# Two input loads of a cross-attention kernel moved from ScalarE's DMA queue to SyncE's

## The diff under test

SyncE issues the load of the other keys' weights behind the second piece of columns, and the load of the query behind the fourth. ScalarE's queue keeps the first heads' weights alone. Semaphores, sizes and everybody's waits are as before.

```diff
             for i in range(len(C_CUT)):
                 columns_load(i)
+                if i == 1:
+                    sp.dma_start(keys_sb[:], keys_in).then_inc(keys_landed, 16)
+                if i == 3:
+                    sp.dma_start(query_sb[:], query_in).then_inc(query_landed, 16)
             sp.dma_start(values_sb[:], values_in).then_inc(values_landed, 16)
             for h in range(3):
                 rows_load(h)
@@
         def _(act):
             act.dma_start(first_sb[:], first_in).then_inc(first_landed, 16)
-            act.dma_start(keys_sb[:], keys_in).then_inc(keys_landed, 16)
-            act.dma_start(query_sb[:], query_in).then_inc(query_landed, 16)
 
             act.wait_ge(dve_init, 1)
```

## What the kernel has to compute

```python
text_ehs, ip_ehs = ctx[:, :-4], ctx[:, -4:]
q   = heads(x @ W_q)
k_t = heads(text_ehs @ W_k);  v_t = heads(text_ehs @ W_v)
probs_t  = softmax(q @ k_t.T * Dh ** -0.5)
text_out = probs_t @ v_t
k_ip = heads(ip_ehs @ W_k_ip);  v_ip = heads(ip_ehs @ W_v_ip)
qsem = l2norm(probs_t @ text_ehs)
fused = q @ k_ip.T * Dh ** -0.5 + 0.5 * (qsem @ l2norm(ip_ehs).T)
probs_ip = softmax(fused) * spatial_mask
out = (text_out + probs_ip @ v_ip) @ W_out + b_out + x
```

## The kernel as it stood

| | before |
|---|---|
| median of 3 executions | 146.69 us (146.46 to 146.82) |
| the profiled execution's own time | 147.09 us |
| its span, slowest core | 145.3 us (cores: 143.9 to 145.3) |
| TensorE busy (PE) | 138.2 us, 95% |
| VectorE, ScalarE, GpSimd busy | 93.9, 88.9, 53.5 us |
| the DMA queue issued by SyncE (q1) | 5150 packets, 5.71 MB |
| the DMA queue issued by ScalarE (q10) | 528 packets, 0.44 MB |
| DMA rate in the first six slices of 3.6 us | 81, 177, 262, 269, 284, 38 GB/s |
| granted clock of TensorE, 40 slices | 9 tenths or more in all but the last |

### Profiler output for the unedited kernel

The page is one execution under the profiler, slowest core; times in us unless marked ns, Lnnn a source line. Parts: engine busy times, 40 slices in busy tenths (PEclk is TensorE's granted clock), DMA queues, the critical chain, the costliest instruction groups (busy, mean ns, idle before and its releaser), DMA issues.

```text
span 145.3 us, 3198 instructions; the slowest of 8 cores (143.9 to 145.3 us)
## 1 busy us (share of the span) xinstructions
PE 138.2 (95%) x1283; PEld 107.8 (74%) x1283; DVE 93.9 (65%) x176; ACT 88.9 (61%) x178; POOL 53.5 (37%) x63
## 2 busy tenths in 40 slices
PE   7989979999999899999999999999999999999982
PEld 7886667775777577787787787778778888888761
DVE  0025896599786888976785885867867744062652
ACT  3033659980396696875866867858849855740240
POOL 5802696542006061073251440630710710628110
PEclk9999999999999999999999999999999999999997
DMA  4898810066700000000000000000000000000000
GB/s 81 177 262 269 284 38 18 0 164 167 219 2 2 5 0 0 5 2 0 5 0 0 5 0 0 0 5 0 0 5 0 2 5 0 0 5 0 0 2 23
DMA packets 5693, 6.35 MB, mean 44 GB/s; under 512 B 1427, under 2 KB 5086, under 8 KB 5678
## 3 DMA queue, kind: packets, MB, share of 16 engines
q1 hardware_dynamic: 5150, 5.71, 14.3%
q10 hardware_dynamic: 528, 0.44, 1.4%
HBM read 4.69 MB, written 0.08 MB: 33 GB/s over the span
## 4 chain that ended last, share of the span: by engine, by line
PE 77%; DVE 11%; DMA 4%; ACT 3%; issue 2%; SPq 0%; DVEq 0%
PE val_ps L1039 22%; PE val_ps L1040 19%; PE val_ps L1042 18%; DVE mx L741 5%; DMA cT_raw<-in_ctxT 4%; PE sc_ps L1007 4%; PE val_ps L899 3%; PE max_ps L973 3%; DVE p_lo L313 2%; PE sc_ps L899 2%; PE max_ps L919 1%; ACT aug L573 1%; DVE aug L668 1%; DVE k_stack L684 1%; PE val_ps L982 1%
## 5 line engine op out<-in xcount | busy, mean ns | idle before, releaser
L1039 PE MATMUL val_ps<-aug,p_hi 128*128 128x269 f16 (+1 forms) x260 | 71.8, 279 | 0.6 <-DVE p_lo L313 0.5
L1040 PE MATMUL val_ps<-aug,p_hi 128*128 128x269 f16 (+1 forms) x260 | 71.4, 278 | 0.0
L1042 PE MATMUL val_ps<-aug,p_lo 128*128 128x269 f16 x240 | 66.7, 278 | 0.0
L593 ACT ACTIVATE p<-sc_ps 128x1024 f32<-128x1024 f32 (+1 forms) x40 | 34.9, 872 | 14.6 <-PE sc_ps L1007 14.6
L741 DVE TENSOR_REDUCE mx<-max_ps 128x2 f32<-128x1024 f32 (+2 forms) x30 | 33.9, 1131 | 13.6 <-PE max_ps L973 8.6
L595 ACT ACTIVATE p_hi<-sc_ps 128x1024 f16<-128x1024 f32 (+1 forms) x40 | 34.9, 873 | 0.0
L319 POOL COPY aug<-v_parts 128x208 f16<-128x208 f16 (+2 forms) x21 | 11.5, 549 | 59.5 <-PE val_ps L1040 59.5
L1039 PEld LDWEIGHTS val_ps<-aug,p_hi 128*128 128x128 f16 (+1 forms) x260 | 25.3, 97 | 7.9 <-issue 1.1
L1040 PEld LDWEIGHTS val_ps<-aug,p_hi 128*128 128x128 f16 (+1 forms) x260 | 25.5, 98 | 3.8
L1042 PEld LDWEIGHTS val_ps<-aug,p_lo 128*128 128x128 f16 x240 | 23.4, 98 | 4.2
L313 DVE TENSOR_TENSOR p_lo<-p,p_hi 128x1024 f16<-128x1024 f32 x20 | 24.5, 1226 | 2.4 <-ACT p_hi L595 2.1
(11 more groups left out here) (135 smaller groups left out, 138.2 us busy)
## 6 DMA issues: line engine op xcount, KB each, us to landing
c_rows<-in_ctx SPq DMA_DIRECT2D x3, 512.0 KB, 10.9
cT_raw<-in_ctxT SPq DMA_DIRECT2D x4, 208.0 KB, 7.0
k_stack<-k_hi SPq DMA_DIRECT2D x8, 103.8 KB, 2.4
image_sb<-in_image SPq DMA_DIRECT2D x1, 536.5 KB, 4.7
cT_raw<-in_ctxT SPq DMA_DIRECT2D x1, 416.0 KB, 8.3
k_stack<-k_lo SPq DMA_DIRECT2D x4, 103.8 KB, 2.4
cT_raw<-in_ctxT SPq DMA_DIRECT2D x1, 349.0 KB, 8.6
values_sb<-in_values SPq DMA_DIRECT2D x1, 228.0 KB, 10.2
```

Source lines behind the costliest of these rows:

```text
L593: nc.scalar.activation(p_32[0:n, :, s0:s0 + k, :].rearrange("p a s q -> p a (s q)"), src, ACT.Exp, bias=P_SHIFT, scale=S_SCALE)
L1039: nc.tensor.matmul(acc, hi, x_hi, start=(s == 0), stop=False)
L1040: last = nc.tensor.matmul(acc, hi, x_lo, start=False, stop=(s == NT - 1))
L1042: nc.tensor.matmul(acc, p_lo[:, par, a, s, :], x_hi, start=False, stop=False)
```

## Measured

Change in run time: -0.36%.

The changed kernel takes 146.28 us (median of 22 executions) against 146.77 us for the kernel before on the same chips (22 executions). The ratio is 0.9964, with a 95% interval of 0.9956 to 0.9972, so the change makes it 0.36% or about 0.5 us faster. Executions in which cores of a die ran at a clearly lower granted clock are left out of this ratio and of all that follow.

What follows compares the result with a forecast made beforehand. TensorE, busy from about 22 us to the end (95%), was taken as the bound, so an early gain should last nearly whole. Removed 0.64, added 0 to 0.2: 146.69 - 0.6 = 146.1 us, range 145.4 to 146.9.

Steps and rivals of the forecast that it cites:

- The mechanism that it named: Early loads: 308 KB of keys' weights and query move beside the second column chunk; an estimated 1.7 us of traffic leaves.
- The wait that can go is 0.64 us, since the filler stands ahead of the piece: TensorE's filler ends at 7.08 us, second chunk's products start at 7.72; chunk lands before 7.08, only 0.64 us can go.
- The keys come in time: Keys' weights land 0.7 us behind the second column chunk, before 7.8 us, and are wanted at 8.05.
- The query has room: Query load took 7.5 us before and is used at 11.46 us, which was said to leave it room.
- The last columns and the rows still come in time: Last columns land near 13.6 us, are used at 14.80 and wanted at 14.2 after the change; margins just hold.
- The way to the other side: Last columns and rows land 1.1 us later, fourth chunk's keys and ScalarE's copy wait: 147.3 us; chance of slower 0.13.

## Afterwards

### Why the prediction was right in size, and where its steps held or missed

The forecast was 146.1 us, 0.6 us faster, with the range 145.4 to 146.9. Measured were 146.28 us, 0.5 us faster (ratio 0.9964, interval 0.9956 to 0.9972). The mechanism that it named, a wait for the second piece of columns that two other loads prolong, is the one that the runs show. The close agreement in size is partly luck, since the start that it took as a floor and the room that it gave the query were both wrong, to opposite sides.

**The main cause.** The keys' weights and the query (308 KB) no longer move beside the second piece of columns, which TensorE waits for early in the prologue. Until that piece had landed, ScalarE's queue had moved 0.23 to 0.34 MB before and 0.04 MB after. The piece lands at 4.4 to 6.1 us instead of 5.3 to 7.7 (means 5.2 and 6.7), and TensorE's waits for it, 0.48 to 0.80 us in four of eight cores, are gone. As the rest of every core from the first value product on is 113.6 to 113.8 us in both kernels, what the latest core has gained by then it keeps. The latest start on the query went from 11.87 to 10.96 us in the profiled executions. That is more than the 0.5 us of the medians, since the two profiled executions were 0.9 us apart (147.09 and 146.16 us): that of before was 0.3 us above its median, that of after 0.1 us below.

**What the runs show of the cause.** It is the order in which the DMA engines serve the loads, the second piece first and the keys right behind it, and not the number of queues:
- With both loads on SyncE's queue but ahead of the piece, the piece landed at 7.2 to 8.2 us and the kernel was 1.2% slower than before (interval 0.7 to 1.6%, from two executions of 147.61 and 149.09 us; in the longer one the clock of the latest core had fallen as well).
- With both on ScalarE's queue but issued 1.5 us later, the piece landed as early as in the change (4.4 to 5.7 us), yet the keys landed at 8.6 to 9.6 us, TensorE waited for them by 1.2 to 2.9 us, and the kernel was 1.3% slower (0.9 to 1.7%).
- With only the keys moved, the query took their place beside the piece (it landed at 5.2 to 6.8 us), the piece landed at 6.6 us in the mean, and the time was 0.2% above that of before. With only the query moved the piece landed at 6.1 us and the ratio was 1.0020 (0.9994 to 1.0046). The two halves of the change do not add up to the whole. With one of them moved, ScalarE's queue still carried 0.13 MB (the keys) or 0.18 MB (the query) before the piece had landed. That the same holds in the executions that were not profiled is not shown, and with the query alone moved these scatter from 146.26 to 148.31 us.

These landings agree with what the Trainium skill's page "DMA: Bandwidth & Descriptors", section "Queues, rings and completion order", states: each DMA engine takes turns between the queues that have work for it, a packet from each, and takes the descriptors of one queue in their order. By that rule a load on a second queue shares as soon as its packets are there: too early for the piece when it is issued at 1.2 us, and beside SyncE's backlog instead of ahead of it when it is issued at 2.7. The traces agree in that packets of both queues move in the same microsecond (in core 4 of before, from 4 to 5 us, 163 of SyncE's queue and 105 of ScalarE's); the single turns are not seen in them.

**The wait that can go is 0.64 us, since the filler stands ahead of the piece.** The wait went and the direction held, but the step was read from one core, and its limit was too strict. In cores 1, 2, 5 and 7 of before there was no such wait, and cores 1 and 5 started on the piece at 6.08 and 5.88 us. After the change all eight cores started before 7.08 us, at 5.99 to 6.89; the core from which the step was read started 1.09 us earlier than before, and not 0.64. What sets the start after the change also differs by core, and the filler is only a part of it. The timeline of core 2 after:

```profile
6.03 1.04 PE L1099 MATMUL max_ps<-ones_sb 128*128 128x128 f32 x4
6.88 0.90 PE L901 MATMUL sc_ps<-cT_raw,wk_stack 128*128 128x208 f32 x4
```

and of core 7:

```profile
5.55 0.61 PE L1099 MATMUL max_ps<-ones_sb 128*128 128x128 f32 x4
5.99 0.87 PE L901 MATMUL sc_ps<-cT_raw,wk_stack 128*128 128x208 f32 x4
```

The same four records of filler take 1.04 and 0.61 us, and the first piece's records 1.61 and 1.08, although the profile gives a granted clock of 1.00, its full level of 2.4 GHz, for both cores from 4 to 8 us. So some cores do their first products at little more than half the pace, and these (cores 2 and 6, from 6.9 us) are now among the latest. But the first record of the clock in the trace stands at 6.92 us in core 2 and at 5.06 us in core 7, about where each of them turns to the faster pace, and ahead of its first record the column reads 1.00 without a measurement. The prediction had taken 7.08 us, the end of a slow filler, as the floor for all. The Trainium skill's page "TensorE: Matmul & The Clock Gate", section "Part 1: The HAM clock gate (the "warmup" mystery)", says that the engine begins at the lower of its two clocks and that the number of slow first matmuls varies from run to run; that agrees with the two durations and with the two first records, but no record here names a lower clock for these products. Without the filler the changed kernel took 145.88 us in a single execution, which points to a few tenths more but proves nothing.

**The keys come in time.** Held by a hair. They were forecast before 7.8 us and landed at 5.9 to 7.3, but TensorE had started sooner than forecast, and one core waited for them by 0.23 us.

**The query has room.** This step missed. It set the 7.5 us that the query took before against its use at 11.46 us, and left out that the load is now issued later, at 3.23 instead of 1.74 us. Behind the fourth piece the query landed at 9.1 to 10.4 us, about 1 us later than before, while VectorE, moved up by the gain, wanted it sooner: in the slowest core VectorE was ready at 10.03 us and the query landed at 10.39. From the first product with the keys to the first with the query TensorE took 3.83 us in that core instead of the 3.34 of an undelayed one, so 0.5 us was given back. Two waits overlap in it. The fourth piece held TensorE up by 0.36 us (9.70 us, 1.15 behind the third piece instead of the usual 0.79), and the query alone would have set the same start on its products, 10.83 us. TensorE was idle for 0.16 us before them, so a timely query alone would have returned no more than that. Two other cores were at 144.3 us against its 144.4, which leaves 0.1 for the kernel in that execution. With the query one place earlier the wait for it was gone and the median the same 146.28 us (ratio 0.9985, 0.9958 to 1.0011), with three cores waiting for the fourth piece instead.

**The last columns and the rows still come in time.** Held. SyncE issued the tail of the columns at 4.72 instead of 3.78 us, and in the slowest core it landed at 12.8 instead of 13.6. The way to the other side, everything behind the moved loads late by 1.1 us, did not occur: the tail's later issue was made up by a shorter time to landing (8.1 instead of 9.8 us).

### What to carry to other kernels

A load on a second queue is not free for the first: its packets move beside those of the first as soon as they are there, so put the load that an engine waits for first and alone, and what is wanted next directly behind it in the same queue. When loads are taken out of the way, take all of them, because the next in the queue moves up into the gap (with the keys gone from ScalarE's queue the query landed at 5.2 to 6.8 us instead of 8.0 to 9.3). Each gain in a prologue makes other loads wanted earlier by as much; set their margins against the new times, and for every core, as the latest core sets the time.

### What the runs showed that was not expected

- A DMA issue on ScalarE does not wait for the activation written ahead of it. With the two loads left on ScalarE's queue, but written behind its first activation, the issues stood at 1.28 and 1.74 us, the activation at 2.51. Only with a wait on that activation's semaphore did they move, to 2.74 and 3.18 us, and then the kernel took 148.35 us.
- With both loads issued late on ScalarE's queue, the wait for the keys left TensorE idle for 2.69 us in one core, and the granted clock, 1.00 before, read 0.75 and then 0.50 (2.4 and 1.2 GHz are its levels). The second chunk of the first keys took 3.10 us there instead of 1.65. That core's span was 147.7 us, 1.2 us above the next. The stretches of 2 us of that core, with columns as in the stretches above:

```profile
8.00:10.00 2.00, 0.42 (x2) 0.42 (x3) 0.31 (x1) 0.00 (x0) 0.00 (x0) 1.00 0.97 291
10.00:12.00 2.00, 2.00 (x12) 1.99 (x11) 0.04 (x1) 0.52 (x1) 0.00 (x0) 0.75 1.02 267
12.00:14.00 2.00, 2.00 (x7) 1.95 (x6) 1.06 (x5) 0.00 (x0) 1.06 (x1) 0.50 0.92 278
```

  So a late load can cost more than its wait. But the length of the wait does not tell when: in another core of the same execution TensorE was idle for 2.94 us and the clock stayed at 1.00, while with both loads ahead of the piece the clock fell in a core after a wait of 1.94 us.
